# A two-layer transformer on one core: layer one's steps in another order, its second norm scaled by GpSimd

### What is the reference?

```python
# layer one (L0), attention
x = x + tanh(g_xattn[0]) * xattn(layernorm(x), ctx)
#   q, k, v = (x or ctx) @ W + b, 16 heads of 8
#   scores = q k^T / sqrt(8), masked to blocks of 32 keys; softmax; @ v; @ Wo + bo
# layer one, feed-forward: each token goes to one of 8 experts
h = layernorm(x)
logits = h @ Wr + br
idx, gate = argmax(logits), max(softmax(logits))
x = x + tanh(g_ffn[0]) * gate * (gelu(h @ W1[idx] + b1[idx]) @ W2[idx] + b2[idx])
# layer two (L1): attention, then 16 projections mixed by a gate; its code is not changed
```

### What was edited?

In layer one's body0 every engine gets another order of steps. TensorE: the first turned probabilities come before the heads' transposition; the values are weighed with quad 0 after the scores, and with quad 1 after queries and keys; the ranking product follows the last turned probabilities and its bank's earlier user is now the copy of the queries; the four subtractions of the maxima come in one row but for the first; the second norm's transposition follows them. Queries and keys no longer wait for the ranking of unit v-4. ScalarE: the copy of the values comes last, the queries' copy right after the keys'. VectorE: maxima 0 and 1 come before the residual and the second statistics, maximum 3 before the ranking. The second norm of layer one is scaled by GpSimd instead of ScalarE, with subtract and multiply from mean and deviation, without the two small products for the shift. SyncE issues the keys' transfers before it stores the context. Two more units are written out ahead of the loop.

```diff
--- before.py
+++ after.py
@@ -315,9 +315,9 @@
         def units(eng, body):
 
 
-            for u in range(-2, 2):
+            for u in range(-2, 4):
                 body(u, u % 2)
-            with eng.Fori(1, UNITS // 2 - 2) as i:
+            with eng.Fori(2, UNITS // 2 - 2) as i:
                 for par in range(2):
                     body(i * 2 + par, par)
             for u in range(UNITS - 4, UNITS + 2):
@@ -422,8 +422,8 @@
                     wait(sp, q["xc_in_psum"], u + 2)
                     load_unit(u + 3, 1 - par)
                 if exists(u + 2):
+                    place_keys(0, u + 2)
                     store_context(u + 2, par)
-                    place_keys(0, u + 2)
                 if isinstance(u, int):
                     if u == -1:
                         sp.dma_start(b2b[:, :], a["L0_ffn_b2"].rearrange("e n -> (e n)").partition_broadcast(P))\
@@ -603,10 +603,33 @@
                 step(g.tensor_tensor(shift_[:, 1, :], shift_[:, 0, :], minus[:, :], ALU.mult))
                 step.end()
 
-            def norm(layer, v):
-                q = s[layer]
-                g.wait_ge(q["vec_ln"], 4 * v + 4)
-                deviation(q["pool_ln"], v, mv, vare, rstd, shift)
+            def norm(v):
+                g.wait_ge(s[1]["vec_ln"], 4 * v + 4)
+                deviation(s[1]["pool_ln"], v, mv, vare, rstd, shift)
+
+            def scale_rows(sem, v, mean_var, var_eps, rstd_, src, dst, used, ready):
+
+                step = Steps(g, sem, v, 2)
+                step(g.tensor_tensor(var_eps[:, :], mean_var[:, :, 1], eps[:, :], ALU.add))
+                step(g.tensor_tensor(rstd_[:, :], var_eps[:, :], half_neg[:, :], ALU.pow))
+                step.end()
+                wait(g, used, v)
+                apart(g)
+                for t in range(2):
+                    ins = g.tensor_scalar(dst[:, t, :], src[:, t, :], mean_var[:, t, 0:1], rstd_[:, t:t + 1],
+                                          ALU.subtract, ALU.mult)
+                ins.then_inc(ready, 1)
+
+            def lower_norm(v, par):
+
+                g.wait_ge(s[0]["vec_ln"], 4 * v + 4)
+                scale_rows(s[0]["pool_ln"], v, mv, vare, rstd, xin[par], xn, s[0]["xc_in_psum"], s[0]["xn_ready"])
+
+            def lower_second_norm(v, par):
+
+                g.wait_ge(s[0]["vec_ln2"], 4 * v + 4)
+                scale_rows(s[0]["pool_ln2"], v, mvb, vareb, rstdb, xr[par][:, :, 0:D], xr[par][:, :, D:2 * D],
+                           s[0]["x1T_in_psum"], s[0]["xn2_ready"])
 
             def residual(layer, v, par):
 
@@ -618,29 +641,17 @@
                 g.tensor_tensor(xb[par][:, :, :], xin[par][:, :, :], bcast(gbo[:, layer, :], 2, 1), ALU.add)\
                     .then_inc(q["residual_ready"], 1)
 
-            def second_norm(layer, u):
-                q = s[layer]
-                g.wait_ge(q["vec_ln2"], 4 * u + 4)
-                deviation(q["pool_ln2"], u, mvb, vareb, rstdb, shiftb)
-
-            def apply_norm(v, par):
-
-                g.wait_ge(s[0]["pool_ln"], 4 * v + 4)
-                wait(g, s[0]["xc_in_psum"], v)
-                apart(g)
-                for t in range(2):
-                    ins = g.tensor_scalar(xn[:, t, :], xin[par][:, t, :], rstd[:, t:t + 1],
-                                          shift[:, 1, t:t + 1], ALU.mult, ALU.add)
-                ins.then_inc(s[0]["xn_ready"], 1)
+            def second_norm(u):
+                g.wait_ge(s[1]["vec_ln2"], 4 * u + 4)
+                deviation(s[1]["pool_ln2"], u, mvb, vareb, rstdb, shiftb)
 
             def body0(u, par):
                 if exists(u + 2):
-                    norm(0, u + 2)
-                    apply_norm(u + 2, par)
-                if exists(u - 1):
-                    second_norm(0, u - 1)
+                    lower_norm(u + 2, par)
                 if exists(u + 1):
                     residual(0, u + 1, 1 - par)
+                if exists(u - 1):
+                    lower_second_norm(u - 1, 1 - par)
                 if exists(u - 2):
                     g.wait_ge(route["pos_ready"], u - 1)
                     apart(g)
@@ -690,7 +701,7 @@
             def hidden_norm(v):
 
                 if exists(v):
-                    second_norm(1, v)
+                    second_norm(v)
 
             def hidden_length(v):
 
@@ -737,7 +748,7 @@
                     residual(1, u + 3, (u + 1) % 2)
                 add(u, "q", 4, 5, 6, 7)
                 if exists(u + 4):
-                    norm(1, u + 4)
+                    norm(u + 4)
                 pad_row(u + 3)
                 add(u, "q", 8, 9)
                 lower_heads(u - 1)
@@ -864,22 +875,21 @@
 
             def body0(u, par):
                 q = s[0]
+                copy_pT(q, u, 0)
                 copy_oT(q, u - 1)
-                copy_pT(q, u, 0)
                 copy_pT(q, u, 1)
                 small_exp(u - 2)
                 copy_xcT(u + 2, par)
-                apply_second_norm(0, u - 1, lambda t: xr[1 - par][:, t, 0:D], lambda t: xr[1 - par][:, t, D:2 * D])
                 copy_pT(q, u, 2)
                 exp_quad(q, u + 1, 0)
                 keys(0, u + 2)
+                queries(0, u + 2)
                 copy_pT(q, u, 3)
+                exp_quad(q, u + 1, 1)
                 copy_x1T(u - 1)
-                exp_quad(q, u + 1, 1)
                 exp_quad(q, u + 1, 2)
-                queries(0, u + 2)
+                exp_quad(q, u + 1, 3)
                 copy_v(q, u + 2, par)
-                exp_quad(q, u + 1, 3)
 
             units(act, body0)
 
@@ -1165,16 +1175,16 @@
                 router_logits(u - 2)
                 router_choice(u - 2)
                 router_onehot(u - 2)
+                max_quad(q, u + 1, 0)
+                max_quad(q, u + 1, 1)
                 if exists(u - 1):
                     wait(v, scattered[1 - par], 16 * (u - 2 + par))
                     add_residual(0, u - 1, 1 - par, xr[1 - par][:, :, 0:D])
                     second_stats(0, u - 1, xr[1 - par])
-                max_quad(q, u + 1, 0)
-                max_quad(q, u + 1, 1)
                 max_quad(q, u + 1, 2)
+                max_quad(q, u + 1, 3)
                 router_rank(u - 2)
                 router_place(u - 2, par)
-                max_quad(q, u + 1, 3)
                 normalise(q, u)
                 if isinstance(u, int) and u == -2:
                     upper_weights()
@@ -1499,8 +1509,7 @@
                 q = s[layer]
                 if exists(v):
                     if layer == 0:
-                        since((v - 4, route["rank_steps"], 6 * (v - 4) + 2), (v - 3, q["x_mid_ready"], v - 2),
-                              (v - 1, q["qk_ready"], v))
+                        since((v - 3, q["x_mid_ready"], v - 2), (v - 1, q["qk_ready"], v))
                     else:
                         since((v - 4, f["s1_ready"], v - 3), (v - 3, q["x_mid_ready"], v - 2),
                               (v - 1, q["qk_ready"], v))
@@ -1624,7 +1633,7 @@
 
                 q = s[0]
                 if exists(w):
-                    since((w + 3, q["qk_ready"], w + 4), (w - 1, route["rank_steps"], 6 * w))
+                    since((w - 1, route["rank_steps"], 6 * (w - 1) + 2), (w + 3, q["qk_ready"], w + 4))
                     pe.wait_ge(q["x1T_ready"], w + 1)
                     for t in range(2):
                         ins = pe.matmul(m1[:, E0 * t:E0 * t + E0], x1T[:, t, :], wr[:, :], start=True, stop=True)
@@ -1633,7 +1642,7 @@
             def router_rank(w):
 
                 if exists(w):
-                    since((w + 1, s[0]["x_mid_ready"], w + 2))
+                    since((w + 4, s[0]["qk_ready"], w + 5), (w + 1, s[0]["x_mid_ready"], w + 2))
                     pe.wait_ge(route["onehot_ready"], 2 * w + 2)
                     for t in range(2):
                         pe.matmul(m1[:, E0 * t:E0 * t + E0], earlier[:, :], onehot[:, t, :], start=True, stop=False)
@@ -1649,26 +1658,26 @@
                 if isinstance(u, int) and u == 0:
                     pe.wait_ge(setup["upper_steps"], 6)
                 router_logits(u - 2)
+                transpose_probs(q, u, 0)
                 transpose_heads(0, u - 1)
-                transpose_probs(q, u, 0)
+                scores(0, u + 1, 1 - par)
+                weigh_values(q, u, par, 0)
+                transpose_probs(q, u, 1)
                 output(0, u - 1)
-                scores(0, u + 1, 1 - par)
-                transpose_probs(q, u, 1)
                 transpose_in(0, u + 2, par)
-                weigh_values(q, u, par, 0)
-                weigh_values(q, u, par, 1)
-                router_rank(u - 2)
                 transpose_probs(q, u, 2)
                 subtract_max(q, u + 1, 0)
                 queries_keys(0, u + 2, par)
+                weigh_values(q, u, par, 1)
                 transpose_probs(q, u, 3)
+                router_rank(u - 2)
                 subtract_max(q, u + 1, 1)
+                subtract_max(q, u + 1, 2)
```

(3 more changed lines are left out.)

### What did one profiled run look like?

One profiled execution on the slowest core, in us unless ns is written; L12 is line 12 of the kernel. 1 busy time (PEld: TensorE's weight loads), 2 busy tenths in 40 slices (PEclk: granted clock), 3 DMA queues, 4 the chain that ended last, 5 costly groups with the idle time before them and its releaser, 6 DMA issues.

```text
span 1720.8 us, 50763 instructions
## 1 busy us (share of the span) xinstructions
PE 1606.1 (93%) x15944; PEld 1394.9 (81%) x15945; DVE 1202.5 (70%) x3915; ACT 1080.1 (63%) x2724; POOL 1181.2 (69%) x1717
## 2 busy tenths in 40 slices
PE   6999999967999598999999999999999999999996
PEld 4777777756889377899889888898888899888885
DVE  3677767753445256788878887887878888877785
ACT  3777777743445355666666676666666666666654
POOL 3555555532345357888888888788878888887785
PEclk9999999987999689999999999999999999999998
DMA  3322222224443100000000000000000000000000
GB/s 85 94 73 73 73 73 73 80 89 104 123 122 105 31 20 11 17 20 14 17 17 20 14 17 17 20 14 17 16 20 17 17 15 19 17 17 11 5 7 10
DMA packets 91909, 68.95 MB, mean 40 GB/s; under 512 B 13936, under 2 KB 87440, under 8 KB 91728
## 3 DMA queue, kind: packets, MB, share of 16 engines
q1 hardware_dynamic: 85072, 53.40, 10.7%
q0 software_dynamic: 5216, 12.89, 2.5%
q10 hardware_dynamic: 1440, 0.41, 0.1%
HBM read 35.74 MB, written 22.52 MB: 34 GB/s over the span
## 4 chain that ended last, share of the span: by engine, by line
PE 79%; DVE 6%; issue 5%; SPq 3%; POOL 3%; DMA 2%; ACT 1%; DVEq 0%; POOLq 0%; ACTq 0%
PE s_bank L1758 13%; PE s_bank L1759 12%; PE s_bank L1760 12%; PE po L1584 7%; PE tb L1569 6%; PE s_bank L1549 4%; PE po L1712 2%; PE s_bank L1700 2%; PE s_bank L1896 2%; PE m L1523 1%; PE m L1610 1%; PE s_bank L1887 1%; PE tb L1758 1%; PE m L1508 1%; PE s_bank L1558 1%
## 5 line engine op out<-in xcount | busy, mean ns | idle before, releaser
L732 POOL TENSOR_TENSOR qkv<-qkv,scaled 128x384 f32<-128x384 f32 x480 | 490.4, 1022 | 135.7 <-ACT scaled L964 99.3
L964 ACT ACTIVATE scaled<-s_bank,wg 128x384 f32<-128x384 f32 x448 | 256.6, 582 | 128.3 <-PE s_bank L1760 126.8
L1758 PE MATMUL s_bank<-proj_hi,hn_hi 128*128 128x384 f32 x896 | 329.8, 368 | 1.1 <-DVE qkv L1364 0.8
L1364 DVE SCALAR_TENSOR_TENSOR qkv<-s_bank,wg,qkv 128x384 f32<-128x384 f32 x448 | 273.9, 611 | 49.3 <-PE s_bank L1760 37.2
L1759 PE MATMUL s_bank<-proj_lo,hn_hi 128*128 128x384 f32 x896 | 302.5, 338 | 0.0
L1760 PE MATMUL s_bank<-proj_hi,hn_lo 128*128 128x384 f32 x896 | 300.9, 336 | 0.0
L844 ACT ACTIVATE pT<-tb 128x512 f32<-128x512 f32 x256 | 152.2, 595 | 168.2 <-PE tb L1569 96.7
L1758 PEld LDWEIGHTS s_bank<-proj_hi,hn_hi 128*128 128x128 f32 x896 | 168.8, 188 | 15.7 <-ACT scaled L964 5.9
L1759 PEld LDWEIGHTS s_bank<-proj_lo,hn_hi 128*128 128x128 f32 x896 | 169.3, 189 | 3.0
L1760 PEld LDWEIGHTS s_bank<-proj_hi,hn_lo 128*128 128x128 f32 x896 | 168.3, 188 | 0.0
L1569 PE MATMUL tb<-ident,prob 128*128 128x128 f32 x1024 | 158.1, 277 | 5.9 <-ACT pT L844 5.9
(11 more groups left out here) (282 smaller groups left out, 3831.1 us busy)
## 6 DMA issues: line engine op xcount, KB each, us to landing
xs<-sorted_in SPq DMA_DIRECT2D x71, 128.5 KB, 2.1
kx<-kT SPq DMA_DIRECT2D x256, 32.0 KB, 1.8
sorted_out<-yo SPq DMA_DIRECT2D x71, 64.0 KB, 1.8
xin<-in_x SPq DMA_DIRECT2D x32, 128.0 KB, 2.2
cin<-in_ctx SPq DMA_DIRECT2D x32, 128.0 KB
ctx_cols<-xcT SPq DMA_DIRECT2D x32, 128.0 KB
w<-in_L_ffn_W SPq DMA_DIRECT2D x16, 256.0 KB, 3.9
xcT<-ctx_cols SPq DMA_DIRECT2D x32, 128.0 KB, 2.2
```

Of the source, the lines that this page charges most:

```text
L732: g.tensor_tensor(into, into, scaled[m % SCALED][:, 0:cols], ALU.add).then_inc(dense_added, 1)
L964: ins = act.activation(into, bank[:, 0:3 * D], ACT.Copy, scale=wg[v % 4][:, 1, k:k + 1])
L1364: v.scalar_tensor_tensor(out=acc, in0=bank[:, 0:3 * D], scalar=wg[w % 4][:, 0, k:k + 1], in1=acc, op0=ALU.mult, op1=ALU.add).then_inc(dens ...
L1758: pe.matmul(bank[:, 0:cols], hi[:, tile], of(proj_hi), start=True, stop=False)
```

### How fast was the old version?

| | |
|---|---|
| time, median of 3 runs | 1718.73 us (1715.82 to 1720.04) |
| the profiled execution's own time | 1722.48 us |
| its span | 1720.8 us |
| granted TensorE clock, mean | 0.968 |
| busy: TensorE, VectorE, ScalarE, GpSimd | 93%, 70%, 63%, 69% |
| busy from 260 to 300 us (of 40 us): TensorE, VectorE, ScalarE, GpSimd | 37.83, 27.95, 30.62, 22.87 us |

### What did the forecast say?

The prediction took TensorE's own work, near 9.4 us a unit, and its order of waiting as the bound; remaining waits made 10.2 us, 0.55 less, and 32 units took 18 us off 1718.7, giving 1701. Predicted 1702 us, 1684 to 1720.

### Did it help?

Change in run time: +1.7%.

| | before | changed |
|---|---|---|
| time, median | 1717.69 us (1713.15 to 1721.13, 8 runs) | 1746.55 us (1742.97 to 1751.19, 8 runs) |
| ratio | | 1.0169, 95% interval 1.0152 to 1.0187 |
| span of the profiled execution | 1720.8 us | 1745.4 us |
| one unit of layer one | 10.77 us | 11.62 us |

The account below looks back on a forecast made before the run.

Parts of the forecast that it names:

- TensorE runs nearly the whole chain: Layer one's chain of waits: TensorE runs it but for at least 13.7%, issue gaps and VectorE, over the 25 us read.
- the waits to remove: TensorE in layer one: heads' transposition for the values' copy, 7.5 us in 26 times; queries and keys behind the rank addition, 0.57 us.
- GpSimd's share of 22.87 of 40 us: GpSimd's busy time in the profile table, cited beside the two scalings that it was to gain.
- GpSimd gains two of about 0.45 us and loses two short steps: GpSimd's work a unit: two scalings come, two short steps go, while ScalarE loses two scalings of 0.49 us.
- TensorE's own work is near 9.4 us a unit: Layer one: TensorE's work within the 10.77 us unit, with its order of waiting setting the rest.
- The 1.5 us a unit of VectorE and issue: Layer one's chain of waits: issue gaps and VectorE, 3.4 us over 2.3 units, taken as not TensorE's own work.
- the 0.55 us that the forecast takes off: Layer one: the predicted saving a unit, from 10.77 to 10.2 us, over 32 units 18 us.
- its terms: A unit of layer one: 9.4 us TensorE's work, 0.3 to 0.4 ranking's wait, 0.15 before heads, 0.2 elsewhere; sum stated 10.2.
- The way to the other side: ScalarE reaches queries a microsecond later, ranking waits, keys arrive late: 0.4 us more a unit; slower by over 0.3%: 0.12.
- Its 1732 us for that case: Whole-kernel time predicted if ScalarE's late queries and late keys cost 0.4 us more a unit.

### Why was the prediction wrong?

The forecast was 1702 us, with a range of 1684 to 1720; 1746.55 us was measured, on the other side. The main cause of the outcome is a ring through GpSimd that the new order closed: ranking product, positions, scatter of unit u-2, first norm of unit u+3, its transposition, queries and keys, and again the ranking product. It takes 11.45 us in the trace of the changed kernel. A unit in the middle of the stage took 11.49 us, against 10.81 us before. Two things set its length, and each was taken out.

- The place of the ranking. With the ranking put back ahead of queries and keys, and all else as changed, the kernel took 1730.3 us; with the new order and the old norms, 1739.2 us. The new order alone therefore costs 1.2%.
- The length of the first norm. GpSimd's scaling by subtract and multiply took 0.79 us, by multiply and add 0.449 us. With the latter form, which gives other rows than the reference's, the changed kernel took 1722.8 us. In the new order the unit follows the norm's length on GpSimd: 2.85 us gives 11.49 us a middle unit, 2.66 us (the old norm with its shift) 11.31, 2.13 us (multiply and add, no shift) 10.78. At the last the ring is no longer than TensorE's own row of pieces, 10.80 us.

The order makes the ring, and 21 of the 29 us come with the old norms too; the slow form makes it longer. By itself the form did no harm, since in the old order GpSimd stood idle for 1.2 us on average ahead of each first norm: with the new norms alone the kernel took 1713.2 us, 0.3% less than before. Why it got faster isn't shown. With the ranking early and the quick form together the changed kernel came to 1714.6 us.

The ring makes 14.9 of the 27.9 us by which layer one's last unit came later, in 22 middle units. The last four units lost 8.3 us more. There TensorE waited for the second norm, which in one unit stood behind a scatter that took 6.17 us to land, and its granted clock fell from 1.00 to 0.50 some 17 us ahead of the last unit's reciprocal: 32 weighing products took 1.92 us at 0.50 and 1.13 us at 1.00. Before, the clock fell from 370 to 372 us, when the last unit's reciprocal, at 371.7 us, was all but reached. What the landing of the scatter, the wait for the second norm and the clock cost one by one was not separated.

Step by step:

- "TensorE runs nearly the whole chain", and the waits to remove were those for the values' copy and for the rank addition. Right that they could be removed: 7.5 to 0.2 us and 1.9 to nothing, from 50 to 350 us. It didn't help, since a longer wait, 16.1 us for the rows of the first norm, took their place.
- GpSimd's share of 22.87 of 40 us was taken as room. This is the step that turned the sign. Even in the changed kernel it stands idle for about 2.1 us in every unit (53.6 us in 25 times), but ahead of the scatter, waiting for positions, and only once in 300 us ahead of the norm, where it is late. Its program order, scatter and then norm, ties the next unit's input to the last unit's ranking, and the prediction followed the ranking only on TensorE.
- "GpSimd gains two of about 0.45 us and loses two short steps." This step failed in size: the durations were taken from rows of another form of the instruction. The two scalings of the second norm and the two of the first all take 0.79 us. The first norm, for which the estimate counted no scaling as longer, became 0.2 us longer: two scalings up by 0.69 us, two small steps and their gaps of about 0.5 us gone.
- "TensorE's own work is near 9.4 us a unit." Also wrong, and it is why the order has little to give even when repaired. The 1.5 us a unit of VectorE and issue in the chain of waits were read as gaps of TensorE. They aren't: while the chain ran over VectorE from 253.90 to 256.38 us, TensorE was by the profile busy for 2.13 of 2.48 us, and for 23.91 of the whole 25 us that were read (us of the stretch, busy us and instructions of TensorE's products, of its weight loads, of VectorE, ScalarE and GpSimd, then clock, DMA share and GB/s):

```profile
253.90:256.38 2.48, 2.13 (x28) 1.74 (x24) 1.97 (x13) 2.36 (x7) 1.66 (x3) 1.00 0.46 157
250.00:275.00 25.00, 23.91 (x372) 19.43 (x371) 17.44 (x79) 19.23 (x44) 14.12 (x28) 1.00 0.23 74
```

All of TensorE's waits of the kernel before came to 12.5 us in 300, 0.45 us a unit, less than the 0.55 us that the forecast takes off. With the ranking early and the quick form, a middle unit took 10.57 us, 0.24 us less than before. The sum itself is slightly off too: 10.77 less 1.5 is 9.3, and its terms add to about 10.1, not 10.2.

- The pieces of TensorE's work depend on the order. In the changed kernel with the quick form a weighing of 16 products by itself took 0.60 us where two in a row took 1.06 us, and queries' two products behind a wait took 0.67 us where the keys' two took 0.43 us. The new order makes three rows of weighings out of two, but two rows of subtractions out of four, so it isn't shown that it pays more in all.
- The way to the other side that it named was ScalarE's late queries and late keys. Not seen: the waits for keys came to 0.6 us in 320 us of the changed kernel, and ScalarE's copy of the queries was in time for the ranking. Its 1732 us for that case is nearer to the outcome by luck.

What is left open: with ScalarE scaling the second norm again, and everything else as changed, the kernel took 1743.0 us, 3.5 us under the whole change. The intervals of the two ratios overlap (1.0113 to 1.0163 and 1.0152 to 1.0187), and the middle units take the same time. Nor was it tried to move the scatter behind the norm on GpSimd, which would need a third buffer of the rows that it reads. And the early ranking was not timed with the quick form and the two small steps for the shift, which would give the reference's rows. SyncE's new order and the two units written out were in every kernel with the new order, the one of 1714.6 us among them, and were not tried alone.

The Trainium skill, in Perfetto Trace Analysis, section Identifying the Most-Contended Engine, says that matmul busy time is a poor measure of how near TensorE is to its limit, and to use the share of the peak rate and the weight loads' busy time instead. The traces here agree as to the weight loads. From 40 to 360 us, in the kernel before and in the changed one with the scalings by multiply and add (rows of the same form):

```profile
40.00:360.00 320.00, 303.66 (x4850) 245.07 (x4849) 223.55 (x991) 234.25 (x530) 182.92 (x389) 1.00 0.26 83
```

```profile
40.00:360.00 320.00, 311.99 (x4843) 244.94 (x4843) 210.92 (x978) 214.81 (x471) 185.45 (x327) 1.00 0.26 82
```

The second has more busy time of products, 311.99 against 303.66 us, and yet does no more of them, 4843 against 4850, in the same stretch. Over all eight kernels the weight loads' time falls in step as the unit gets longer, from 249.84 us at 10.63 us a unit to 230.90 us at 11.62, while the products' time doesn't: 300.60 us at 10.66 us a unit and 304.84 us at 11.18.

### What carries over to other kernels?

An engine with idle time can still set the pace, if its program order puts work that waits for late data ahead of work that another engine needs next: look where its idle time stands, not how much there is. In the same way, time of another engine in a chain of waits isn't idle time of the engine that one wants to speed up: read its own busy time in that stretch. When a step is moved later, follow its result through every engine up to the next thing that each of them would do. And a duration is taken from a row with the same operations, not only the same shape.

### What did the runs show of the hardware?

GpSimd's tensor_scalar on 128x128 floats took 0.79 us as subtract and multiply, and 0.445 to 0.449 us as multiply and add, with the same tiles and two scalars of a column each. In the new order the slower form was worth about 24 us, 1746.6 against 1722.8 us. Which of the two operations makes it, or whether it is their order, was not tried.

The granted clock of TensorE was 1.00, its upper level of 2.4 GHz, from 40 to 360 us in all eight kernels, so the longer middle units owe nothing to it. In the changed kernel it was 0.64 from 382 to 384 us and 0.50, the lower level of 1.2 GHz, from 384 us on, after TensorE had been busy for 0.79 us of the two from 380 to 382 and for 0.93 us of the next two. What the lower clock cost by itself was not separated from the waits.
